# Layer 3's attention scores: the sum of three parts moved from VectorE into PSUM, and its copy to ScalarE

**Trace summary.** The page is one execution under the profiler, slowest core; times in us unless marked ns, Lnnn a source line. Parts: engine busy times, 40 slices in busy tenths (PEclk is TensorE's granted clock), DMA queues, the critical chain, the costliest instruction groups (busy, mean ns, idle before and its releaser), DMA issues. The chain is left out here.

```text
span 6205.8 us, 72989 instructions
## 1 busy us (share of the span) xinstructions
PE 4102.0 (66%) x13609; PEld 2656.2 (43%) x13609; DVE 3901.3 (63%) x14117; ACT 2016.1 (32%) x5893; POOL 3803.6 (61%) x3491
## 2 busy tenths in 40 slices
PE   1655454455517999878888865666666567777774
PEld 0544444444413444333333333444444345555553
DVE  2444444444443222276666667888888879999998
ACT  0422222222202222200000003555555366777673
POOL 2488888888840000077777753777777457777773
PEclk9877777777758999966566656777878777777776
DMA  5777777777784444433333321444444345555553
GB/s 188 169 107 105 105 108 105 105 108 105 106 188 142 149 143 141 146 105 105 105 105 106 105 73 59 112 112 113 113 113 112 83 135 160 161 161 164 161 162 114
DMA packets 492836, 769.49 MB, mean 124 GB/s; under 512 B 69302, under 2 KB 384076, under 8 KB 492358
## 3 DMA queue, kind: packets, MB, share of 16 engines
q0 software_dynamic: 240736, 445.53, 34.7%
q1 hardware_dynamic: 251702, 319.83, 16.2%
HBM read 505.58 MB, written 265.39 MB: 124 GB/s over the span
## 5 line engine op out<-in xcount | busy, mean ns | idle before, releaser
L965 POOL DMA_INDIRECT a_rows<-head_table,a_index x1664 | 1590.2, 956 | 524.7 <-issue 378.5
L733 POOL DMA_INDIRECT sums<-e_sums,e_index x832 | 1302.0, 1565 | 421.0 <-DMA sums<-e_sums,e_index 189.3
L803 POOL DMA_INDIRECT e_rows<-msg_table,e_index x832 | 786.9, 946 | 1088.4 <-DVE e_index L814 854.7
L1288 PE MATMUL a_psum<-a_rows,a_S 128*128 128x272 f32 (+1 forms) x3328 | 1216.3, 526 | 69.0 <-DVE agg L1183 67.6
L866 PE MATMUL e_psum<-e_rows,e_S 128*128 128x256 f32 x1664 | 867.1, 637 | 188.0 <-DMA e_rows<-msg_table,e_index 113.8
L1288 PEld LDWEIGHTS a_psum<-a_rows,a_S 128*128 128x128 f32 x3328 | 823.5, 264 | 282.6 <-DVE agg L1183 112.7
L695 PE MATMUL e_psm<-e_M,e_S 128*128 128x128 f32 x1664 | 384.3, 424 | 753.3 <-DVE e_unused L672 753.3
L1183 DVE TENSOR_TENSOR agg<-agg,a_psum 128x128 f32 (+2 forms) x3328 | 811.9, 284 | 74.7 <-PE a_psum L1288 57.1
L695 PEld LDWEIGHTS e_psm<-e_M,e_S 128*128 128x128 f32 x1664 | 356.5, 325 | 794.7 <-DVE e_unused L672 794.6
L609 PE MATMUL n_pm<-agg,n_hT 128*128 128x512 f32 x1568 | 686.9, 596 | 0.0
L866 PEld LDWEIGHTS e_psum<-e_rows,e_S 128*128 128x128 f32 x1664 | 387.2, 284 | 668.0 <-DMA e_rows<-msg_table,e_index 283.3
(11 more groups left out here) (227 smaller groups left out, 5603.4 us busy)
## 6 DMA issues: line engine op xcount, KB each, us to landing
msg_table<-n_msg SPq DMA_DIRECT2D x49, 2048.0 KB, 7.5
e_srow<-src_step SPq DMA_DIRECT2D x104, 512.0 KB
a_loc_row<-loc_step SPq DMA_DIRECT2D x104, 512.0 KB
a_rows<-head_table,a_index POOLq DMA_INDIRECT x1664
sums<-n_zero SPq DMA_DIRECT2D x4, 6400.0 KB, 41.1
f_part<-sums SPq DMA_DIRECT2D x28, 896.0 KB
sums<-e_sums,e_index POOLq DMA_INDIRECT x832
e_rows<-msg_table,e_index POOLq DMA_INDIRECT x832, 2.7
```

The lines of the kernel that those rows point to most:

```text
L733: nc.gpsimd.indirect_dma_start(t["sums"][k][:, :], bass.IndirectOffsetOnAxis(ap=index[:, u, g:g + 1], axis=0), sums[:, u, g, :], None, com ...
L803: nc.gpsimd.indirect_dma_start(rows[:, u, g, :], None, t["msg_table"][:, :], bass.IndirectOffsetOnAxis(ap=index[:, u, g:g + 1], axis=0)).t ...
L965: nc.gpsimd.indirect_dma_start(rows[:, u, g, 0:F + H], None, t["head_table"][:, :], bass.IndirectOffsetOnAxis(ap=index[:, u, g:g + 1], axi ...
L1288: nc.tensor.matmul(p_sum[g % 4][:, 0:WL], S[:, u, g, :], rows[:, u, g, 0:WL], start=True, stop=True).then_inc(s["sum_done"], 1)
```

**Starting point.**

| quantity | value |
|---|---|
| time, median of 3 runs | 6210.19 us (6204.71 to 6210.28) |
| the profiled execution: time, span | 6207.52 us, 6205.8 us |
| mean granted TensorE clock | 0.754 |
| 5200 to 5600 us (layer 3's edges), busy of 400 us | TensorE matmuls 297.65, VectorE 373.38, ScalarE 281.63, GpSimd 298.00 |
| the same stretch | granted clock 0.77, 313 gathers, 162 GB/s |
| 4000 to 4200 us (layer 2's edges), busy of 200 us | TensorE matmuls 134.47, VectorE 174.05, ScalarE 102.99, GpSimd 151.56, 159 gathers |

**Task.**

```python
h = jnp.einsum('nf,fhd->nhd', x, W)
a_src = jnp.sum(h * att_src, axis=-1)
a_dst = jnp.sum(h * att_dst, axis=-1)
e = jax.nn.leaky_relu(a_src[src] + a_dst[dst], NEG_SLOPE)
e_max = jax.ops.segment_max(e, dst, num_segments=N)
e_exp = jnp.exp(e - e_max[dst])
denom = jax.ops.segment_sum(e_exp, dst, num_segments=N)
alpha = e_exp / (denom[dst] + 1e-16)
msg = h[src] * alpha[:, :, None]
out = jax.ops.segment_sum(msg, dst, num_segments=N)
```

**Change tried.** TensorE runs three matmuls a step instead of one, each with the 8 columns of one part, into the same 8 columns of PSUM, so that PSUM adds them up; the 8 steps take 24 matmuls instead of 8. The result of 64 columns (192 before) is copied to SBUF by ScalarE, inside the making of the next batch's one-hots, ahead of the activation that writes ST. VectorE's reduction is gone. The waits of TensorE and VectorE on the copied scores stay.

```diff
-        p_a, p_scale = bank_a[:, 0:3 * HG], bank_a[:, 3 * HG:3 * HG + H]
+        p_a, p_scale = bank_a[:, 0:HG], bank_a[:, HG:HG + H]
...
                     if leaky:
                         act.wait_ge(s["st_half"], b + 1)
-                        freed(act, s["a_done"], b)
+                        if b:
+                            take_scores(b - 1)
                         nc.scalar.activation(ST[:, :], loc_row[:, :], ACT.Relu, bias=t["ones"][:, 0:1], scale=-1.0).then_inc(s["st_made"], 1)
+
+                def take_scores(b):
+
+                    act.wait_ge(s["a_done"], b + 1)
+                    freed(act, s["raised"], 2 * b - 3)
+                    nc.scalar.copy(a[:, b % 2, :], p_a).then_inc(s["a_in"], 1)
...
                         one_hots(*ahead(it, u, 3))
+                    elif leaky and exists(b + 2):
+                        take_scores(b + 2)
...
-                def take_scores(it, u):
-
-                    dve.wait_ge(s["a_done"], it * U + u + 1)
-                    nc.vector.reduce_sum(a[:, u % 2, :].rearrange("p (g h) -> p g h", h=H),
-                                         p_a.rearrange("p (g k h) -> p g h k", g=G, k=3), AX.X).then_inc(s["a_in"], 1)
-
...
                     add(it, u, tile, (5,))
-                    if leaky and exists(b + 2):
-                        take_scores(*ahead(it, u, 2))
                     add(it, u, tile, (6, 7))
...
                     scan_down(0, u)
-                    if leaky:
-                        take_scores(0, u)
                     differences(0, u, (0, u + 1))
...
                     for g in range(G):
-                        last = nc.tensor.matmul(p_a[:, g * 3 * H:(g + 1) * 3 * H], ST[:, g * P:(g + 1) * P],
-                                                parts[:, bass.ds(tile[g], 1), :, :].rearrange("p a k h -> p (a k h)"), start=True, stop=True)
+                        for k in range(3):
+                            last = nc.tensor.matmul(p_a[:, g * H:(g + 1) * H], ST[:, g * P:(g + 1) * P],
+                                                    parts[:, bass.ds(tile[g], 1), k, :].rearrange("p a h -> p (a h)"), start=k == 0, stop=k == 2)
                     last.then_inc(s["a_done"], 1)
```

**Estimate beforehand.** Layer 3's loop through TensorE's scores and sums was taken as the bound: 1.9 us more less 0.6 us slack makes 9.91 + 1.3 = 11.2 us against 10.26, about 97 us over 102 batches: 6305 us, 8 in 10 between 6235 and 6370.

**Effect.** The kernel now needs 3.6% more time.

| quantity | before | after |
|---|---|---|
| time, median | 6210.23 us (6204.71 to 6214.36, 4 runs) | 6433.07 us (6432.06 to 6434.53, 4 runs) |
| ratio | | 1.036, 95% interval 1.0342 to 1.0378: slower |
| span of the profiled execution | 6205.8 us | 6432.4 us |
| layer 3, from one join to the next, 5300 to 6100 us | 10.24 us | 12.54 us |
| granted TensorE clock there | 0.78 | 0.73 |

A forecast was written before the change was run, and what follows sets the result against it.

The forecast's parts named there:

- 16 more pairs of weight load and matmul a batch: TensorE's queue, between joined maxima and second half of the sums: on the loop, +0.95 us a batch, about 97 us.
- the second half of the sums: TensorE, after the scores in layer 3's loop: its loads end at 5713.05 in the batch read; no lengthening was forecast.
- ScalarE's copy: ScalarE, ahead of a 1.13 us activation, in a queue idling 2.7 us a batch: given nothing.
- The price of narrow matmuls: TensorE's scores: 0.12 us each, set by the weight load and not the columns; 16 cost 1.9 us more.
- the slack that was nearly none: Between turned maxima and VectorE's score additions: 0.6 us to spare, so the additions start only about 1.3 us later.
- VectorE's saving: VectorE loses the 0.35 us reduction, about 0.27 us in its queue; GpSimd's gathers still need 10.0 us a batch.
- a way to a gain: TensorE: narrow matmuls under 0.07 us apart stay within the slack, batch near 10.0 us, 6190 us; chance of faster 0.08.

**Why the prediction had the right direction and less than half of the size.**

The forecast was 6305 us, 95 us more than before; measured were 6433 us, 223 us more. The forecast took its times from one batch of the kernel before, 9.91 us long, added 1.9 us for 16 pairs, took off 0.6 us of slack, and set the 11.2 us against the mean batch of 10.26 us. Measured were 12.54 us against 10.24 us. All times within a batch are from layer 3's edges between 5300 and 6100 us.

**The main cause is as forecast: 16 more pairs of weight load and matmul a batch, in a place of TensorE's queue that lies on the loop.** VectorE's join (the short scans that carry the running maxima from step to step) releases TensorE; TensorE works off the scores, then the second half of the sums; VectorE adds the sums, forms the differences and, after ScalarE's exponentials and the weighing, joins again. With 8, 16 and 24 score matmuls and ScalarE's copy, the kernel took 6230, 6326 (one run) and 6433 us. With all 24, but run ahead of the turning of the join's result, where TensorE waits anyway, it took 6240 us.

**The price of narrow matmuls: right.** The prediction put a pair at 0.12 us whatever its columns, and 16 of them at 1.9 us. The scores' loads end 2.10 us later, 0.131 us a pair. Eight matmuls of 24 columns and eight of 8 columns take the same time: the loads end 1.43 and 1.40 us after the join. The Trainium skill, TensorE: Matmul & The Clock Gate, LDWEIGHTS (loading the stationary operand), puts a weight load at its columns over 1.2 GHz, an estimate of 107 ns for 128; the traces agree within a tenth, with 99 ns before and 102 ns after.

**The step that failed most: the second half of the sums was taken over at its old length.** The prediction read 2.08 us for its eight loads from one batch, and left that unchanged. After, it takes 3.16 us, in all 63 batches between 3.07 and 3.17 us, with a granted clock of 0.50 to 0.52 (0.78 in the batch read before). Against the batch that was read this is 1.08 us missing, against the mean batch before (2.62 us) 0.54 us. So half of the miss was there before the change: the batch that was read was a quick one, 9.91 us where the mean was 10.24 us, and it was set against that mean. With 16 score matmuls a batch the stage took 3.15 us already, and with 8 narrow ones, as many as before, 2.84 us. So what lowers the clock is not in proportion to the added matmuls; what does was not isolated.

How much the clock is worth can be read from the kernel before. Its 28 batches (of 77) with this stage at 0.50 took 10.53 us on average, the other 49 took 10.09 us. That all batches after are at 0.50 therefore explains some 0.3 us of the 2.3 us a batch, an estimate. The other 2.0 us stand between batches at the same clock (10.53 and 12.54 us), which fits the 2.10 us by which the pairs put off the end of the scores' loads.

**The second step that failed: the slack that was nearly none.** The prediction let 0.6 us of the delay vanish between the turned maxima and VectorE's score additions. On average that gap was 0.58 us before and is 0.48 us after, and in no batch of either kernel was it under 0.43 us. Most of it is the time of VectorE's last addition of sums. That addition and the turning of the maxima both come behind the second half of the sums, and end up side by side: in the batch after, TensorE's last sum releases the addition at 5710.23 us, the turned maxima are ready at 5710.21 us, and the score additions follow at 5710.64 us. A delay ahead of this fork reaches both branches, so the gap behind it takes next to none of it.

From the batch that was read (VectorE's score additions 5.00 us after the join) to the mean after (7.85 us) the delay is 2.85 us, and not 1.3: about 2.0 for the pairs and 1.08 for the sums, less 0.13 that the gap took and 0.1 for the turning of the maxima. The rest of the loop is 0.2 us shorter than in that batch (4.69 against 4.91 us).

**VectorE's saving: rightly given nothing.** VectorE went from 749 to 605 us busy of 800 and only waited more. With the copy put back on VectorE beside the 24 matmuls the kernel took 6431.3 us (one run), as with ScalarE's. With one part's matmul and VectorE's copy (0.22 us in place of the 0.35 us reduction) it took 6211.8 us, ratio to the kernel before 1.0004 (0.9994 to 1.0014): no gain was measured without the added pairs either. The second half of the sums was longer there, 2.89 us against 2.62 us, and may have used up what the shorter instruction gave; that was not separated.

**ScalarE's copy: given nothing, and in this change it costs nothing, for a reason that was not named.** It ends 4.35 us after the join, when VectorE needs it only at 7.85 us. The added matmuls hide it. With one part's matmul alone VectorE could start on the scores at 5.5 us (where it does with its own copy), but waits for the copy behind ScalarE's one-hots in 34 of 76 batches, and the kernel took 6230.2 us, 18 us more than with VectorE's copy. The prediction had also named a way to a gain: narrow matmuls that follow each other in under 0.07 us, and 6190 us. It was closed by the price of the pairs, and with 8 pairs a batch, so without that price, ScalarE's copy kept the kernel 23 us above the one before.

**What to carry to other kernels.**

Before adding matmuls to save a reduction, count weight loads and not columns, and look where in TensorE's queue they stand: the kernel with the same 24 matmuls stood 223 us above the one before with them behind the semaphore that closes the loop, and 33 us with them ahead of it, where TensorE was waiting (with VectorE's copy 17 us). Take every term of a loop as a mean over its batches, the clock-dependent ones above all, and count a gap as slack only where the two branches do not both start behind the delay. Work moved to another engine comes out at that engine's place in its own order: a copy behind 4.7 us of one-hots is late as soon as nothing else is later.

**What the runs showed of the hardware.**

The spacing of the bfloat16 pairs (128 x 128 weights, 24 or 8 moving columns) does not follow the granted clock. Before, the mean spacing from load to load was 0.13 us in the 28 batches with the clock near 0.50 in this stretch and in the 50 with it near 1.00, and after it was 0.13 us in the 22 near 0.50; a batch's 24 loads took 3.03 us at 0.50. The Trainium skill, TensorE: Matmul & The Clock Gate, Back-to-back issue gap, says that the spacing in a stream of loads and matmuls is set by both operations, with about 81 ns at 128 moving columns. That the load takes part in it agrees with these rows, as it fills 99 to 102 ns of the spacing. The spacing here is 130 ns with far fewer columns, and the measurement decides.

The float32 sums do follow it: eight loads in 3.16 us at 0.50 against 2.08 us at 0.78, and 1.70 us in the one batch before that had 1.00. A busier TensorE did not bring a higher clock by itself. Between 5300 and 6100 us its matmuls were busy 592 us at 0.78 before, 635 us at 0.73 after, and 736 us at 0.79 with the scores ahead of the join.
